# Attention and expert layers on eight cores: the far mask by row groups, the heads' reciprocals in PSUM, and new orders of work

## The chip, the cores and the metric

The kernel runs on all eight cores of one Trainium2 chip. The metric is the device time of the slowest core in microseconds. The kernel before takes 102.22 us, the median of 3 runs (101.97 to 102.22).

## The reference, cut to what matters

The input is (4, 1024, 256). Two sublayers follow each other, each on a normalized input and with a residual:

```python
x = x + attn(layernorm(x))     # 16 heads of 16, 2 key/value heads, window of 64 positions around each query
x = x + ffn(layernorm(x))      # 16 experts of 256 x 256, all computed, gated by the top 6 of a softmax

scores = einsum('bgrsd,bgswd->bgrsw', qg, k_win)      # 64 keys for each query
out    = einsum('bgrsw,bgswd->bgrsd', softmax(scores), v_win)
out @ Wo + bo

gate = top-6 probabilities over their sum, 0 elsewhere
out  = sum over e of (x @ expert_w[e]) * gate[:, e]
```

Keys and values outside the sequence are zero before the window is cut, so they take part in the softmax with score 0.

## The kernel before, in words

Each core has 512 positions (half a sequence) and 32 more on either side. They are 4 tiles of 128; attention works in 8 units, unit k being tile k // 2 and key/value head k % 2. Then come 32 expert units M, unit k being tile k // 8 and the pair of experts 2 (k % 8) and the next. No loop runs over tiles: every engine works through a list of tags written out by hand (`PE_ORDER` for TensorE, `ACT_ORDER` for ScalarE, `DVE_ORDER` for VectorE, `POOL_ORDER` for GpSimd, `SP_ORDER` for the DMA queue). Every tag waits by semaphore for its inputs and for its buffers. An engine never passes over a tag that must wait. The tags and a tag's number:

- LA, LV, LP, LX: layer norm of row block k (statistics on VectorE, L592 to L600; the power on GpSimd, L424; `xn` on VectorE, L611). EX writes the edges of `exists` (L616). WK and WQ lay out weights. T and TC transpose x (L841) and copy it. K and Q are the projections (L848, L859), copied by VectorE and ScalarE.
- S (L876): scores of a unit, in the four banks of `a_ps`. VectorE then merges two diagonal blocks (S, L647, which needs `upper` from GpSimd's UP by way of VectorE's UP) and takes the maxima (SM, L654). MT transposes them and QM puts them into `qm` (L661).
- SF (L884 to L890): four matmuls put the far mask, -1e30 for keys outside a query's window, into the four banks, and ST (L898) adds the transposed scores on it, 16 matmuls of 32 rows. ScalarE takes the exponential (ST, L502) and its f16 part (PH, L508), GpSimd the rest (PL, L438).
- VT, V2: the values, as three bf16 parts. PV (L915, L916): the heads, with the sum of the probabilities as the 49th column. VectorE adds three parts (`osum`, L674), takes the reciprocal of the sums (`rden`, L676), both under the tag PV, and multiplies (PD, L683). OT transposes, WO (L927) multiplies by Wo.
- WO, WS, WA, XN: the residual and the second norm. X2T (L932) transposes; its fp32r part is ScalarE's, the remainder `x2_l` VectorE's (L707). LG (L940) are the router's logits; R 10 t + s are the ten steps of tile t's gate on VectorE, RE the exponential.
- E: expert e's weights as an fp32r part (ScalarE, L497) and a remainder (L642 on VectorE or L431 on GpSimd, whichever list has the tag). They are used by the M units (L953), six matmuls of 512 columns. An M is read by ScalarE and summed by GpSimd (k % 8 in 0, 1, 2, 4; L536, L449) or accumulated by VectorE (L735). BO adds the bias rows, MY, MA and the last M finish a tile, Y stores it.
- F: matmuls on a constant tile with no result.

Banks go round by lists made from `PE_ORDER`: `misc` (two banks, tags VT, MT, PV, OT, WO, X2T, LG), `a_ps` (S and SF in turn) and `e_ps` (K, Q, T, M); behind the last ST the units M take turns over six banks. A tag waits until the tag that had its bank before has been read. For PV that is the reciprocal (`o_rec`).

## Time and profile before

| | us |
|---|---|
| median of 3 runs | 102.22 |
| the profiled execution | 102.05 |
| its span on the slowest core (core 7) | 100.0 |
| spans of the eight cores | 98.6 to 100.0 |
| busy: TensorE, weight loads | 91.1, 71.0 |
| busy: VectorE, GpSimd, ScalarE | 68.6, 61.0, 49.4 |

The busy time of one engine says how much of the span it worked; the rows below are of core 7 and count from the start of its span. "idle before" is the time in which the engine stood before a group, with the engine that ended it. PE is TensorE, PEld its weight loads, DVE VectorE, ACT ScalarE, POOL GpSimd, SP the DMA queue's engine.

### The profile page before, as it was taken

Reading aid. Unit: us, or ns where it says so; the run is one execution under the profiler, and the core shown is the slowest. Engines: PE = TensorE matmul, PEld = TensorE weight load, DVE = VectorE, ACT = ScalarE, POOL = GpSimd, SP = SyncE. Lnnn points to the kernel's source line nnn. Section 1 sums busy time; section 2 is a strip of 40 time slices with the busy share of each in tenths; the row PEclk is TensorE's granted clock in tenths of the full one; section 3 lists DMA queues with packets and bytes.
Section 4 is the critical chain, followed back from the end, with each engine's and each line's share of the span. In section 5 each row is a group of like instructions: output and inputs, shape, how many; then the busy total and the mean of one; then the engine's idle time right before and its main releaser. Section 6 shows DMA issues by size and latency. Waiting matters only on the chain.

```text
span 100.0 us, 2536 instructions; the slowest of 8 cores (98.6 to 100.0 us)
## 1 busy us (share of the span) xinstructions
PE 91.1 (91%) x903; PEld 71.0 (71%) x903; DVE 68.6 (69%) x213; ACT 49.4 (49%) x104; POOL 61.0 (61%) x70
## 2 busy tenths in 40 slices
PE   5979887999979979999999999999989999999950
PEld 4748674777747747786788888888758888888840
DVE  5377597408982997988599992915478975855681
ACT  5003577899379969403987565110233470064200
POOL 6557470089959946990405799998554578005920
PEclk9999999999999999999999999999999999999999
DMA  2999997337427000000000000000000000000031
GB/s 61 142 262 243 315 308 285 67 148 216 118 95 216 0 3 7 0 7 0 0 0 10 0 0 0 0 0 0 0 0 0 7 0 0 0 27 26 0 105 52
DMA packets 3035, 6.80 MB, mean 68 GB/s; under 512 B 336, under 2 KB 1616, under 8 KB 3024
## 3 DMA queue, kind: packets, MB, share of 16 engines
q1 hardware_dynamic: 3024, 6.65, 23.2%
q8 instruction: 7, 0.11, 0.4%
q14 instruction: 4, 0.03, 0.1%
HBM read 6.12 MB, written 0.52 MB: 66 GB/s over the span
## 4 chain that ended last, share of the span: by engine, by line
PE 60%; DVE 14%; issue 7%; ACT 7%; POOL 6%; DMA 2%; DVEq 0%; POOLq 0%
PE a_ps L953 27%; PE e_ps L953 16%; PE a_ps L898 3%; PE misc L927 3%; POOL rstd L424 3%; DMA xh<-x_in 2%; ACT we_h L497 2%; ACT prob_h L508 2%; ACT prob L502 2%; POOL upper_f L418 2%; DVE o L683 2%; PE a_ps L876 2%; PE misc L921 2%; DVE qm L661 2%; DVE acc L735 1%
## 5 line engine op out<-in xcount | busy, mean ns | idle before, releaser
L438 POOL TENSOR_TENSOR prob_l<-prob,prob_h 128x1024 f16<-128x1024 f32 x8 | 17.4, 2184 | 5.9 <-ACT prob_h L508 5.8
L953 PE MATMUL a_ps<-we_h,x_h 128*128 128x512 f32 x40 | 16.4, 410 | 0.0
L953 PE MATMUL a_ps<-we_h,x_l 128*128 128x512 f32 x40 | 15.8, 395 | 0.0
L953 PE MATMUL a_ps<-we_l,x_h 128*128 128x512 f32 x40 | 15.7, 394 | 0.0
L449 POOL TENSOR_TENSOR acc_p<-acc_p,tmp 128x512 f32<-128x512 f32 x8 | 10.4, 1296 | 4.3 <-ACT tmp L536 3.9
L431 POOL TENSOR_TENSOR we_l<-we_raw,we_h 128x512 fp32r<-128x512 f32 x8 | 10.7, 1340 | 3.7 <-ACT we_h L497 3.7
L735 DVE SCALAR_TENSOR_TENSOR acc<-a_ps,gate,acc 128x256 f32<-128x256 f32 x18 | 8.7, 482 | 2.7 <-PE a_ps L953 2.3
L502 ACT ACTIVATE prob<-a_ps 128x1024 f32<-128x1024 f32 x8 | 8.2, 1023 | 4.5 <-PE a_ps L898 4.4
L449 POOL TENSOR_TENSOR acc_p<-tmp 128x512 f32<-128x512 f32 x4 | 5.2, 1299 | 8.5 <-ACT tmp L536 8.4
L536 ACT ACTIVATE tmp<-e_ps,gate 128x256 f32<-128x256 f32 x15 | 6.3, 471 | 7.3 <-POOL acc_p L449 6.7
L497 ACT ACTIVATE we_h<-we_raw 128x512 fp32r<-128x512 f32 x16 | 9.2, 634 | 0.0
L953 PE MATMUL e_ps<-we_h,x_h 128*128 128x512 f32 x22 | 9.2, 418 | 0.0
L953 PEld LDWEIGHTS a_ps<-we_h,x_l 128*128 128x128 f32 x40 | 7.5, 188 | 1.7
L953 PE MATMUL e_ps<-we_h,x_l 128*128 128x512 f32 x22 | 8.7, 395 | 0.0
L953 PE MATMUL e_ps<-we_l,x_h 128*128 128x512 f32 x22 | 8.7, 394 | 0.0
L953 PEld LDWEIGHTS a_ps<-we_l,x_h 128*128 128x128 f32 x40 | 7.5, 189 | 1.5
L953 PEld LDWEIGHTS a_ps<-we_h,x_h 128*128 128x128 f32 x40 | 7.5, 188 | 1.5
L508 ACT ACTIVATE prob_h<-prob 128x1024 f16<-128x1024 f32 x8 | 8.5, 1057 | 0.1
L859 PE MATMUL e_ps<-xT,wq 128*128 128x128 f32 (+1 forms) x48 | 8.3, 316 | 0.0
L647 DVE COPY_PREDICATED a_ps<-upper,a_ps 128x256 f32<-128x256 uint8 x8 | 3.4, 424 | 5.6 <-PE a_ps L876 5.5
L859 PEld LDWEIGHTS e_ps<-xT,wq 128*128 128x128 f32 x48 | 6.7, 191 | 0.7
L642 DVE TENSOR_TENSOR we_l<-we_raw,we_h 128x512 fp32r<-128x512 f32 x8 | 6.9, 878 | 0.0
(138 smaller groups left out, 199.5 us busy)
## 6 DMA issues: line engine op xcount, KB each, us to landing
we_raw<-ew SPq DMA_DIRECT2D x8, 512.0 KB, 5.3
x<-xr_in SPq DMA_DIRECT2D x1, 512.0 KB, 11.3
out<-y SPq DMA_DIRECT2D x4, 128.0 KB, 1.8
xh<-x_in SPq DMA_DIRECT2D x3, 128.0 KB, 3.5
xh<-x_in SPq DMA_DIRECT2D x1, 256.0 KB, 5.3
wo<-wo_in SPq DMA_DIRECT2D x1, 256.0 KB, 10.6
w<-w_in SPq DMA_DIRECT2D x1, 195.5 KB, 4.6
w<-w_in SPq DMA_DIRECT2D x1, 144.0 KB, 4.7
```

The source lines that it names most:

```text
L431: nc.gpsimd.tensor_tensor(we_l[:, k], we_raw[:, k], we_h[:, k].bitcast(F32), ALU.subtract).then_inc(e_low_pool, 1)
L438: nc.gpsimd.tensor_tensor(prob_l2[:, k % 2], prob2[:, k % 2], prob_h2[:, k % 2], ALU.subtract).then_inc(pl_pool, 1)
L449: nc.gpsimd.tensor_tensor(acc_p[:, :], tmp[:, 0, :] if a == 1 else acc_p[:, :], tmp[:, a % 2, :], ALU.add).then_inc(p_seq, 1)
L497: nc.scalar.activation(we_h[:, k], we_raw[:, k], ACT.Copy).then_inc(e_high, 1)
L502: nc.scalar.activation(prob2[:, k % 2].rearrange("p (s b n) -> p b s n", s=PER_TILE, b=RG), a_ps[:, :, 0:PER_TILE * P].rearrange("p b (s n ...
L508: nc.scalar.activation(prob_h2[:, k % 2], prob2[:, k % 2], ACT.Copy).then_inc(ph_done, 1)
L536: last = nc.scalar.activation(dst, unit_bank(k, h), ACT.Copy, scale=scale)
L642: nc.vector.tensor_tensor(we_l[:, k], we_raw[:, k], we_h[:, k].bitcast(F32), ALU.subtract).then_inc(e_low_dve, 1)
L647: nc.vector.copy_predicated(both[:, :, :, 0:QB], upper[:, :, :].rearrange("p (b s) n -> p b s n", b=RG), both[:, :, :, WINDOW:KEYS]).then_ ...
L735: nc.vector.scalar_tensor_tensor(out=dst, in0=unit_bank(k, h), scalar=scale, in1=before, op0=ALU.mult, op1=ALU.add).then_inc(acc_seq, 1)
L859: last = nc.tensor.matmul(eb[:, i * n:(i + 1) * n], wq[:, g, kc, j * P:(j + 1) * P], xT[:, kc, HALF + toks.start:HALF + toks.stop], start= ...
L953: last = nc.tensor.matmul(eb, x[:, c, toks], w[:, 2 * g:2 * g + 2, c, :], start=(n == 0), stop=(n == len(parts) - 1))
```

## The change

- Far mask: `far` becomes 128 x 2 x 128, one block of 128 columns for each half of a 64-query block, and SF becomes eight matmuls of 32 rows (row group b for bank b) and 128 columns, in two rounds over the four banks. GpSimd's UP is split: UP 0 writes `ident_b` and `upper_f`, UP 1 the mask, in eight selects of 32 x 256.
- The reciprocals go into 8 columns of the same PSUM bank as the heads (`inverses`), and PD reads them there. The bank is free for the next tag only after PD (`o_done`).
- New orders on GpSimd, ScalarE, VectorE and TensorE; the DMA queue's stays. Some places: on VectorE EX is ahead of LX 0, LA 2 ahead of WK, RW and E move, and `XN 1, E 6, R 3, E 4, X2T 1, LG 1` follow each other; on ScalarE WQ 1 is first; on GpSimd PL 6 and PL 7 come ahead of most of the expert sums; on TensorE SF 0 and ST 0 are ahead of T 2.

```diff
--- before.py
+++ after.py
@@ -89,45 +89,45 @@
     ("EL", 6), ("LANDED", 6), ("EL", 7), ("Y", 0), ("Y", 1), ("Y", 2), ("Y", 3),
 ]
 POOL_ORDER = [
...
+    ("LP", 0), ("LP", 1), ("UP", 0), ("LP", 2), ("UP", 1), ("LP", 3), ("E", 5), ("BO", 1), ("PL", 0), ("V2", 0), ("BO", 0), ("BO", 3), ("E", 3),
+    ("PL", 1), ("E", 1), ("V2", 1), ("PL", 2), ("PL", 3), ("V2", 2), ("WA", 0), ("E", 13), ("V2", 3), ("PL", 4), ("E", 7), ("PL", 5), ("WA", 1), ("E",
+    9), ("PL", 6), ("BO", 2), ("M", 1), ("PL", 7), ("WA", 2), ("M", 2), ("M", 4), ("E", 11), ("MY", 0), ("M", 9), ("E", 15), ("M", 10), ("M", 12),
+    ("MY", 1), ("WA", 3), ("M", 17), ("M", 18), ("M", 20), ("MY", 2), ("M", 25), ("M", 26), ("M", 28), ("MY", 3),
 ]
 ACT_ORDER = [
...
+    ("WQ", 1), ("TC", 0), ("WQ", 0), ("Q", 0), ("Q", 1), ("TC", 1), ("VT", 0), ("Q", 2), ("E", 5), ("RW", 0), ("ST", 0), ("PH", 0), ("TC", 2), ("VT",
+    1), ("E", 2), ("Q", 3), ("V2", 0), ("E", 3), ("ST", 1), ("E", 7), ("VT", 2), ("PH", 1), ("E", 9), ("E", 1), ("Q", 4), ("Q", 5), ("ST", 2), ("Q",
+    6), ("PH", 2), ("E", 0), ("Q", 7), ("VT", 3), ("V2", 1), ("E", 4), ("ST", 3), ("OT", 0), ("PH", 3), ("E", 8), ("V2", 2), ("E", 10), ("E", 11),
+    ("V2", 3), ("ST", 4), ("E", 13), ("PH", 4), ("OT", 1), ("X2T", 0), ("ST", 5), ("PH", 5), ("E", 6), ("E", 12), ("RE", 0), ("ST", 6), ("PH", 6),
+    ("OT", 2), ("X2T", 1), ("ST", 7), ("PH", 7), ("E", 14), ("E", 15), ("RE", 1), ("M", 0), ("M", 1), ("M", 2), ("M", 4), ("M", 8), ("M", 9), ("X2T",
+    2), ("M", 10), ("M", 12), ("RE", 2), ("OT", 3), ("M", 16), ("M", 17), ("X2T", 3), ("M", 18), ("RE", 3), ("M", 20), ("M", 24), ("M", 25), ("M",
+    26), ("M", 28),
 ]
 DVE_ORDER = [
...
+    ("LA", 0), ("LV", 0), ("LA", 1), ("LV", 1), ("EX", 0), ("LX", 0), ("LX", 1), ("LA", 2), ("WK", 0), ("TC", 0), ("UP", 0), ("K", 0), ("LV", 2),
+    ("LA", 4), ("LX", 2), ("LA", 3), ("S", 0), ("SM", 0), ("S", 1), ("LV", 3), ("SM", 1), ("QM", 0), ("LX", 3), ("LX", 4), ("VT", 0), ("K", 1), ("QM",
+    1), ("S", 2), ("SM", 2), ("E", 2), ("VT", 1), ("K", 2), ("QM", 2), ("VT", 2), ("S", 3), ("SM", 3), ("PV", 0), ("PD", 0), ("QM", 3), ("S", 4),
+    ("RW", 0), ("SM", 4), ("PV", 1), ("E", 0), ("PD", 1), ("VT", 3), ("QM", 4), ("S", 5), ("SM", 5), ("WO", 0), ("PV", 2), ("PD", 2), ("WS", 0),
+    ("WA", 0), ("QM", 5), ("PV", 3), ("XN", 0), ("S", 6), ("PD", 3), ("SM", 6), ("X2T", 0), ("QM", 6), ("WO", 1), ("WS", 1), ("S", 7), ("LG", 0),
+    ("SM", 7), ("PV", 4), ("WA", 1), ("PD", 4), ("R", 0), ("QM", 7), ("R", 1), ("PV", 5), ("PD", 5), ("R", 2), ("XN", 1), ("E", 6), ("R", 3), ("E",
+    4), ("X2T", 1), ("LG", 1), ("R", 10), ("R", 4), ("R", 5), ("R", 6), ("R", 7), ("R", 8), ("R", 9), ("R", 11), ("E", 10), ("WO", 2), ("E", 12),
+    ("E", 8), ("R", 12), ("R", 13), ("R", 14), ("R", 15), ("WS", 2), ("WA", 2), ("R", 16), ("M", 3), ("R", 17), ("R", 18), ("PV", 6), ("R", 19),
+    ("XN", 2), ("PD", 6), ("M", 11), ("M", 14), ("X2T", 2), ("PV", 7), ("PD", 7), ("LG", 2), ("R", 20), ("R", 21), ("R", 22), ("R", 23), ("R", 24),
+    ("R", 25), ("M", 6), ("R", 26), ("R", 27), ("M", 5), ("R", 28), ("M", 13), ("R", 29), ("WO", 3), ("WS", 3), ("WA", 3), ("E", 14), ("XN", 3), ("M",
+    22), ("X2T", 3), ("MA", 1), ("LG", 3), ("R", 30), ("R", 31), ("M", 21), ("R", 32), ("R", 33), ("R", 34), ("M", 19), ("MA", 0), ("R", 35), ("R",
+    36), ("R", 37), ("R", 38), ("R", 39), ("M", 15), ("MA", 2), ("M", 30), ("M", 29), ("M", 7), ("M", 27), ("M", 23), ("MA", 3), ("M", 31),
 ]
 PE_ORDER = [
     ("F", 0), ("F", 1), ("F", 2), ("F", 3), ("F", 4), ("F", 5), ("F", 6), ("F", 7), ("F", 8), ("F", 9), ("F", 10), ("F", 11), ("F", 12), ("F", 13),
...
+    ("T", 0), ("F", 14), ("F", 15), ("F", 16), ("K", 0), ("Q", 0), ("Q", 1), ("S", 0), ("T", 1), ("VT", 0), ("K", 1), ("S", 1), ("MT", 0), ("Q", 2),
+    ("SF", 0), ("ST", 0), ("T", 2), ("VT", 1), ("MT", 1), ("S", 2), ("Q", 3), ("K", 2), ("SF", 1), ("ST", 1), ("Q", 4), ("MT", 2), ("VT", 2), ("S",
+    3), ("PV", 0), ("Q", 5), ("SF", 2), ("ST", 2), ("Q", 6), ("MT", 3), ("S", 4), ("Q", 7), ("PV", 1), ("VT", 3), ("SF", 3), ("ST", 3), ("OT", 0),
+    ("MT", 4), ("S", 5), ("WO", 0), ("PV", 2), ("SF", 4), ("ST", 4), ("MT", 5), ("F", 17), ("PV", 3), ("S", 6), ("F", 18), ("OT", 1), ("X2T", 0),
+    ("SF", 5), ("ST", 5), ("MT", 6), ("WO", 1), ("LG", 0), ("S", 7), ("PV", 4), ("M", 0), ("SF", 6), ("MT", 7), ("ST", 6), ("PV", 5), ("M", 1), ("OT",
+    2), ("SF", 7), ("X2T", 1), ("ST", 7), ("WO", 2), ("LG", 1), ("M", 2), ("M", 3), ("M", 11), ("M", 8), ("M", 4), ("M", 9), ("PV", 6), ("M", 14),
+    ("M", 10), ("X2T", 2), ("M", 12), ("M", 6), ("M", 5), ("PV", 7), ("M", 13), ("LG", 2), ("M", 17), ("M", 22), ("OT", 3), ("M", 18), ("WO", 3),
+    ("M", 16), ("M", 19), ("M", 21), ("X2T", 3), ("M", 15), ("LG", 3), ("M", 20), ("M", 25), ("M", 24), ("M", 29), ("M", 7), ("M", 30), ("M", 26),
+    ("M", 28), ("M", 27), ("M", 23), ("M", 31),
 ]
 
 M_RING = [tag for tag in PE_ORDER if tag[0] in ("VT", "MT", "PV", "OT", "WO", "X2T", "LG")]
@@ -194,7 +194,7 @@
         hot = sb("hot", [P, P], F32R)
         ident = sb("ident", [P, P], F32)
         ident_b = sb("ident_b", [P, P], BF16)
-        far = sb("far", [P, P], BF16)
+        far = sb("far", [P, SUB // QB, P], BF16)
         upper = sb("upper", [P, PER_GROUP, QB], U8)
         upper_f = sb("upper_f", [P, PER_GROUP, QB], BF16)
         expo = sb("expo", [P, 8], F32)
@@ -219,7 +219,7 @@
         prob2 = sb("prob2", [P, 2, PER_TILE * 512], F32)
         prob_h2, prob_l2 = sb("prob_h2", [P, 2, PER_TILE * 512], F16), sb("prob_l2", [P, 2, PER_TILE * 512], F16)
         osum = sb("osum", [P, 2, PER_TILE * PAIRS, HD], F32)
-        rden = sb("rden", [P, 2, PER_TILE * PAIRS], F32)
+        spare = sb("spare", [P, 8], F32)
         o = sb("o", [P, 2, PER_TILE, GROUPS, PAIRS, HD], F32)
         oT = sb("oT", [P, 2, P], F32)
 
@@ -255,7 +255,7 @@
         wq_laid, wk_laid = sem("wq_laid"), sem("wk_laid")
         e_high, e_low_dve, e_low_pool = sem("e_high"), sem("e_low_dve"), sem("e_low_pool")
         zeroed, hot_up, warm_up, wp_zero = sem("zeroed"), sem("hot_up"), sem("warm_up"), sem("wp_zero")
-        ones_up, ident_up, masks_up, upper_up = sem("ones_up"), sem("ident_up"), sem("masks_up"), sem("upper_up")
+        ones_up, ident_up, masks_up, far_up, upper_up = sem("ones_up"), sem("ident_up"), sem("masks_up"), sem("far_up"), sem("upper_up")
         ln1_stat, ln1_mv, ln1_ve, ln1_rstd = sem("ln1_stat"), sem("ln1_mv"), sem("ln1_ve"), sem("ln1_rstd")
         xn_ready, t_full, xT_act, xT_dve = sem("xn_ready"), sem("t_full"), sem("xT_act"), sem("xT_dve")
         q_full, q_done, k_full, k_done = sem("q_full"), sem("q_done"), sem("k_full"), sem("k_done")
@@ -290,6 +290,10 @@
         def heads_out(k, w):
 
             return misc_bank(("PV", k))[:, 0:PER_TILE * PAIRS * w].rearrange("p (a w) -> p a w", w=w)
+
+        def inverses(k):
+
+            return misc_bank(("PV", k))[:, PER_TILE * PAIRS * VW:PER_TILE * PAIRS * (VW + 1)]
 
         def grp(b):
             return slice(b * QB, (b + 1) * QB)
@@ -388,7 +392,7 @@
             nc.gpsimd.memset(ident[:, :], 0.0).then_inc(ones_up, 1)
             nc.gpsimd.memset(expo[:, :], -0.5).then_inc(ones_up, 1)
             nc.gpsimd.memset(ident_b[:, :], 0.0).then_inc(ones_up, 1)
-            nc.gpsimd.memset(far[:, :], 0.0).then_inc(ones_up, 1)
+            nc.gpsimd.memset(far[:, :, :], 0.0).then_inc(ones_up, 1)
             nc.gpsimd.memset(upper_f[:, :, :], 1.0).then_inc(ones_up, 1)
             pool.wait_ge(ones_up, 5)
             nc.gpsimd.affine_select(out=ident[:, :], in_=ident[:, :], compare_op=ALU.not_equal, fill=1.0, base=0,
@@ -399,25 +403,28 @@
 
             for tag in POOL_ORDER:
                 kind, k = tag
-                if kind == "UP":
+                if kind == "UP" and k == 0:
                     nc.gpsimd.affine_select(out=ident_b[:, :], in_=ident_b[:, :], compare_op=ALU.not_equal, fill=1.0, base=0,
                                             pattern=[[-1, P]], channel_multiplier=1).then_inc(masks_up, 1)
-                    for r in range(2):
-                        part = far[r * SUB:(r + 1) * SUB, :]
+                    for r in range(RG):
                         pool.wait_ge(masks_up, 1 + r)
-                        nc.gpsimd.affine_select(out=part, in_=part, compare_op=ALU.is_ge, fill=FAR, base=0,
-                                                pattern=[[1, P]], channel_multiplier=-1).then_inc(masks_up, 1)
-                    for r in range(2):
-                        part = far[r * SUB:(r + 1) * SUB, :]
-                        pool.wait_ge(masks_up, 3 + r)
-                        nc.gpsimd.affine_select(out=part, in_=part, compare_op=ALU.is_ge, fill=FAR, base=WINDOW - 1,
-                                                pattern=[[-1, P]], channel_multiplier=1).then_inc(masks_up, 1)
-                    for r in range(RG):
-                        pool.wait_ge(masks_up, 5 + r)
                         part = upper_f[grp(r), :, :]
                         nc.gpsimd.affine_select(out=part, in_=part, compare_op=ALU.is_gt, fill=0.0, base=0,
                                                 pattern=[[0, PER_GROUP], [-1, QB]], channel_multiplier=1).then_inc(masks_up, 1)
-                    pool.wait_ge(masks_up, 5 + RG)
+                    pool.wait_ge(masks_up, 1 + RG)
+                if kind == "UP" and k == 1:
+                    for r in range(RG):
+                        if r > 0:
+                            pool.wait_ge(far_up, r)
+                        part = far[grp(r), :, :]
+                        nc.gpsimd.affine_select(out=part, in_=part, compare_op=ALU.is_ge, fill=FAR, base=0,
+                                                pattern=[[-QB, SUB // QB], [1, P]], channel_multiplier=-1).then_inc(far_up, 1)
+                    for r in range(RG):
+                        part = far[grp(r), :, :]
+                        pool.wait_ge(far_up, RG + r)
+                        nc.gpsimd.affine_select(out=part, in_=part, compare_op=ALU.is_ge, fill=FAR, base=WINDOW - 1,
+                                                pattern=[[QB, SUB // QB], [-1, P]], channel_multiplier=1).then_inc(far_up, 1)
+                    pool.wait_ge(far_up, 2 * RG)
                 if kind == "LP":
                     lo, hi = LN1_GROUPS[k]
                     pool.wait_ge(ln1_ve, nth(DVE_ORDER, ("LV", k)))
@@ -620,7 +627,7 @@
                     nc.vector.tensor_tensor(rw[:, :, EXPERTS:2 * EXPERTS], chunks(w1[:, W_R:W1_ALL]), rw[:, :, 0:EXPERTS].bitcast(F32),
                                             ALU.subtract).then_inc(rw_ready, 1)
                 if kind == "UP":
-                    dve.wait_ge(masks_up, 5 + RG)
+                    dve.wait_ge(masks_up, 1 + RG)
                     nc.vector.tensor_copy(upper[:, :, :], upper_f[:, :, :]).then_inc(upper_up, 1)
                 if kind == "TC":
                     dve.wait_ge(t_full, nth(PE_ORDER, ("T", 0)))
@@ -668,12 +675,12 @@
                     if k >= 2:
                         dve.wait_ge(o_done, nth(DVE_ORDER, ("PD", k - 2)))
                     if k // GROUPS in WHOLE:
-                        nc.vector.reciprocal(rden[:, k % 2, :], heads_out(k, HD + 1)[:, :, HD]).then_inc(o_rec, 1)
+                        nc.vector.reciprocal(inverses(k), heads_out(k, HD + 1)[:, :, HD]).then_inc(o_rec, 1)
                     else:
                         part = heads_out(k, VW)
                         nc.vector.tensor_reduce(osum[:, k % 2, :, :], part[:, :, 0:3 * HD].rearrange("p a (s d) -> p a d s", s=3),
                                                 AX.X, ALU.add).then_inc(o_sum, 1)
-                        nc.vector.reciprocal(rden[:, k % 2, :], part[:, :, 3 * HD]).then_inc(o_rec, 1)
+                        nc.vector.reciprocal(inverses(k), part[:, :, 3 * HD]).then_inc(o_rec, 1)
                 if kind == "PD":
                     t, g = k // GROUPS, k % GROUPS
                     dve.wait_ge(o_rec, nth(DVE_ORDER, ("PV", k)))
@@ -681,7 +688,7 @@
                         dve.wait_ge(ot_full, nth(PE_ORDER, ("OT", t - 2)))
                     total = heads_out(k, HD + 1)[:, :, 0:HD] if t in WHOLE else osum[:, k % 2, :, :]
                     nc.vector.tensor_tensor(o[:, t % 2, :, g, :, :], total.rearrange("p (s a) d -> p s a d", s=PER_TILE),
-                                            rden[:, k % 2, :].rearrange("p (s a b) -> p s a b", s=PER_TILE, b=1).broadcast_to([P, PER_TILE, PAIRS, HD]),
+                                            inverses(k).rearrange("p (s a b) -> p s a b", s=PER_TILE, b=1).broadcast_to([P, PER_TILE, PAIRS, HD]),
                                             ALU.mult).then_inc(o_done, 1)
                 if kind == "WO":
                     dve.wait_ge(wo_full, nth(PE_ORDER, tag))
@@ -756,10 +763,7 @@
                 if kind == "MT":
                     pe.wait_ge(qm_done, nth(DVE_ORDER, ("QM", last[1])))
                 if kind == "PV":
-                    if last[1] // GROUPS in WHOLE:
-                        pe.wait_ge(o_done, nth(DVE_ORDER, ("PD", last[1])))
-                    else:
-                        pe.wait_ge(o_rec, nth(DVE_ORDER, last))
+                    pe.wait_ge(o_done, nth(DVE_ORDER, ("PD", last[1])))
                 if kind == "OT":
                     pe.wait_ge(oT_done, nth(ACT_ORDER, last))
                 if kind == "WO":
@@ -883,11 +887,12 @@
                     last.then_inc(mt_full, 1)
                 if kind == "SF":
                     wait_a(tag)
-                    pe.wait_ge(masks_up, 5)
-                    for b in range(RG):
-                        half = slice(b % 2 * SUB, (b % 2 + 1) * SUB)
-                        one = ident_b[half, half].rearrange("p (s n) -> p s n", s=1).broadcast_to([SUB, PER_TILE * SETS, SUB])
-                        nc.tensor.matmul(a_ps[:, b, 0:PER_TILE * P], far[half, :], one, start=True, stop=False)
+                    pe.wait_ge(far_up, 2 * RG)
+                    for h in range(SUB // QB):
+                        for b in range(RG):
+                            cols = a_ps[:, b, 0:PER_TILE * P].rearrange("p (a n) -> p a n", n=SUB)[:, :, h * QB:(h + 1) * QB]
+                            one = ident_b[grp(b), grp(b)].rearrange("p (a n) -> p a n", a=1).broadcast_to([QB, PER_TILE * SETS, QB])
+                            nc.tensor.matmul(cols, far[grp(b), h, :], one, start=(h == 0), stop=False)
                 if kind == "ST":
                     t, g = k // GROUPS, k % GROUPS
                     pe.wait_ge(qm_done, nth(DVE_ORDER, ("QM", k)))

```

## Rows read from the trace of the kernel before

**Rows 1.** Busy time by stage: stretch, length, PE busy, clock, DMA share, GB/s.

```profile
17.00:50.00 33.00, 31.23 (x534) 1.00 0.23 68
50.00:95.00 45.00, 44.55 (x229) 1.00 0.01 4
```

**Rows 2.** Timeline of PE: start, length, line, operation, idle before and its releaser.

```profile
28.41 0.44 PE L866 MATMUL misc<-ident,kst 128*128 128x128 f32 x2 [0.65 <-DVE qm L661]
...
37.14 0.41 PE L921 MATMUL misc<-ident,o 128*128 128x128 f32 x2 [0.68 <-DVE o L683]
...
47.70 0.44 PE L921 MATMUL misc<-ident,o 128*128 128x128 f32 x2 [0.30 <-DVE qm L661]
...
75.09 0.41 PE L921 MATMUL misc<-ident,o 128*128 128x128 f32 x2 [0.45 <-DVE o L683]
```

**Rows 3.** Timeline near 56 us; then two lines' lengths, min/median/max in ns.

```profile
56.19 1.30 POOL L449 TENSOR_TENSOR acc_p<-tmp 128x512 f32<-128x512 f32 x1 [0.67 <-ACT tmp L536]
56.32 1.72 DVE L642 TENSOR_TENSOR we_l<-we_raw,we_h 128x512 fp32r<-128x512 f32 x1
...
L683 DVE TENSOR_TENSOR o<-osum,rden x8: 280/292/1041, 26.5 to 73.9; 128x128 f32<-128x128 f32 x8
L661 DVE TENSOR_TENSOR qm<-misc,q x8: 403/414/425, 16.5 to 47.2; 128x256 f32<-128x256 f32 x8
```

**Rows 4.** Timeline of DVE, its last operation.

```profile
97.35 0.48 DVE L735 SCALAR_TENSOR_TENSOR y<-misc,gate,acc 128x256 f32<-128x256 f32 x1
```

**Rows 5.** The chain of waits: start, length, engine, tile, line, count.

```profile
28.84 0.32 PE a_ps L890 x4
29.17 0.66 PE a_ps L898 x16
...
42.83 0.52 PE a_ps L876 x32
...
93.62 1.39 PE e_ps L953 x6
```

**Rows 6.** Timeline of PE: first of PV 0's 16 matmuls, and what follows them.

```profile
23.26 0.19 PE L915 MATMUL misc<-v,prob_h 128*128 128x49 bf16 x1
...
23.75 0.59 PE L876 MATMUL a_ps<-kst,q 32*64 32x96 f32 x32
```

**Rows 7.** Timeline of POOL, two groups of selects of UP.

```profile
6.88 0.73 POOL L408 TENSOR_SCALAR_AFFINE_SELECT far<-far 64x128 bf16<-64x128 bf16 x2
...
8.54 1.96 POOL L418 TENSOR_SCALAR_AFFINE_SELECT upper_f<-upper_f 32x256 bf16<-32x256 bf16 x4
```

**Rows 8.** Start: tile w's first transfer and its landing; PE's K 0 and T 2.

```profile
L362 SPq DMA_DIRECT2D w<-w_in x1: 423/423/423, 1.7 to 1.7; - x1
...
DMA to landing us min/median/max: 4.6/4.7/4.7
...
8.03 1.10 PE L848 MATMUL e_ps<-xT,wk 128*128 128x256 f32 x4
...
15.89 0.70 PE L841 MATMUL e_ps<-ident,xn 128*128 128x128 f32 x4 [0.52 <-DVE kst L632]
```

**Rows 9.** Timeline of POOL at 48 and 63 us; the page's group of PH.

```profile
48.78 1.27 POOL L431 TENSOR_TENSOR we_l<-we_raw,we_h 128x512 fp32r<-128x512 f32 x1 [3.72 <-ACT we_h L497]
...
63.10 4.24 POOL L438 TENSOR_TENSOR prob_l<-prob,prob_h 128x1024 f16<-128x1024 f32 x2
...
L508 ACT ACTIVATE prob_h<-prob 128x1024 f16<-128x1024 f32 x8 | 8.5, 1057 | 0.1
```

**Rows 10.** Timeline of DVE, 46 to 48 us, and PE's first unit behind the attention.

```profile
46.20 0.56 DVE L674 TENSOR_REDUCE osum<-misc 128x128 f32<-128x384 f32 x1 [0.15 <-PE misc L916]
...
46.90 0.29 DVE L683 TENSOR_TENSOR o<-osum,rden 128x128 f32<-128x128 f32 x1
...
47.56 0.68 DVE L642 TENSOR_TENSOR we_l<-we_raw,we_h 128x512 fp32r<-128x512 f32 x1
...
50.28 0.59 PE L953 MATMUL a_ps<-we_h,x_h 128*128 128x512 f32 x1
```

32 rows, old and new, of tables (ACT_ORDER, DVE_ORDER, PE_ORDER, POOL_ORDER) are left out of this document.

## The prediction

> **What bounds the kernel now.** Start with busy time per engine by stage. On core 7, the slowest, TensorE is busy 31.2 of the 33 us from 17 to 50 and 44.6 of the 45 us from 50 to 95, always at the full clock (1.00, the 2.4 GHz level) [rows 1]. So after 17 us the time is the sum of TensorE's work, plus the holes in it, plus a tail. TensorE's timeline shows the holes: 0.65, 0.68, 0.30 and 0.45 us, each ended by VectorE, 2.1 us together [rows 2]. Next, what makes VectorE late: its timeline beside GpSimd's. An operation that reads only SBUF gets longer while a GpSimd tensor-tensor runs. A remainder of an expert (tag E) takes 0.68 us alone [rows 10] and 1.72 us when it meets a GpSimd sum that began 0.13 us before; the heads' product (PD) takes 0.29 at the median and 1.04 once, and that once made the 0.45 us hole. `qm`, with one operand in PSUM, never takes more than 0.42 in eight [rows 3]. The tail is VectorE's: 2.8 us from the end of TensorE's second last unit (95.01) to 97.83 [rows 4, 5].
>
> **The change, part by part.** The sum goes against the profiled execution (102.05 us, span 100.0, so 2.05 us around it); that is 0.17 below the median 102.22 of the runs.
>
> *Far mask (SF).* Before: 4 matmuls of 64 rows and 256 columns, 0.32 us in the chain of waits [rows 5], eight times. After: 8 of 32 rows and 128 columns; each group of four touches four different row groups and banks, so half the columns pass one after another (256 instead of 512). Nearest rows: 16 matmuls of PV, 16-bit and with a weight load each, in 0.49 us, 31 ns each with the change of step [rows 6]; 16 fp32 matmuls of ST, 32 rows, in 0.66, 41 ns each; 32 of S in 0.52, 16 ns each [rows 5]. The ends are 8 x 16 = 0.13 and 8 x 41 = 0.33; PV's pace, its change of step taken out (6 ns of the 31), gives 8 x 25 = 0.20. I take 0.20 (the type is PV's): 0.12 saved each, 0.96 us in all, ends +0.1 and -1.5. The row fits a modest gain. The Trainium skill (TensorE: Matmul & The Clock Gate, Measured speedup vs the span model) puts four 32-row matmuls at 3.07 times the speed of one after another; on 80 ns each with half the columns that would be 8 x 40 / 3.07, an estimated 0.10 us, and the sum would be 0.8 us lower.
>
> *Reciprocals in PSUM.* PD then has a PSUM operand and should behave like `qm`: 0.29 us always [rows 3]. Direct gain: the 0.45 us hole ahead of OT3. In the new order PV7 stands 4.7 us ahead of OT3 (M13, LG2, M17, M22 between), so this hole goes in any case: -0.45, nothing late behind it. Price: the PSUM bank of PV is held until PD, some 0.3 us longer. In the new ring of banks the followers are the next PV (PV1, PV3, PV5, PV7), each over 1.5 us of TensorE work behind, and OT0, X2T0, X2T1 and OT3, which stand at or behind an OT that waits for the same PD anyway: 0, ends 0 and +0.3. Writing and reading PSUM instead of SBUF: no row for the write; the reciprocal and PD together take 0.5 us now, and `qm` shows 0.13 more for twice PD's elements; ends -0.05 and +0.1 per head, eight times, behind other work: 0.
>
> *Masks on GpSimd.* The far mask took four selects at 0.43 us from start to start, `upper_f` takes four of 32x256 at 0.51. Now UP 0 keeps `ident_b` and `upper_f`, about 2.5 us, and UP 1 is eight selects of 32x256: 8 x 0.51 = 4.1 us [rows 7], 2.4 us more in all. UP 1 runs from about 11.35 to 15.4 us; SF0 then needs it and the maxima of S1, which come at 15.55: hidden, with 0.15 us of cover. Behind UP 1 in GpSimd's queue waits LP3 (15.4 to 16.15), for it LX3 and LX4 on VectorE, behind them K1 (VectorE, 17.4), and for K1 TensorE's T2. That is the first new wait: T2 at 17.45, 0.8 us after ST0's end.
>
> *Order at the start.* EX now stands ahead of LX0 and needs w0: issued at 1.7, landing 4.6 to 4.7 later, so 6.35 [rows 8]; LX0 moves from 5.67 to 6.66, T0 ends at 7.9, LA2 (0.66) and WK stand ahead of VectorE's xT copy, which ends at 8.8, and K0 moves from 8.03 to 8.9. WQ1 ahead of TC0 needs w1 (2.65 + 4.7 = 7.35): hidden. From there TensorE works through to S1. SF0 and ST0 (0.98 us of the old length) are now done before T2, so T2's fair mark is 15.89 + 0.98 = 16.87 [rows 5, 8]; it comes at 17.45: +0.6, its own SF saving of 0.12 in it.
>
> *17 to 38 us.* I went through the new orders with the starts and lengths of the rows. The waits that VT2 and K2 had (0.65 and some 0.4 in small ones) go; OT0 waits 0.55 for PD1, which stands behind E0. OT0 comes at 31.2; the old kernel with the same work done: 29.75 + 0.52 (S4) + 0.97 (Q7) + 0.33 (VT3) = 31.57, so -0.4 with four SF savings in it. OT1 waits for PD3, and that order is PV3, XN0, S6, PD3: about 0.75 us, as before (0.68). There is a race in it. XN0 reads only SBUF, and E13 on GpSimd becomes ready, by ScalarE's cast, at the same tenth of a microsecond (36.65). If GpSimd begins first XN0 waits 1.3 us, and OT1 with it: ends 0 and +1.3. At OT1: 37.75 against 37.14 + 0.52 = 37.66: +0.1.
>
> *38 to 51 us, where I expect the loss.* PL6 stood at 63 us, and GpSimd was idle around 47 (3.72 us before 48.78) [rows 9]. Now it follows E9 and runs as soon as its input is there. Let t be ST6's end on TensorE. ScalarE: ST6 and PH6, 1.0 us each, so PL6 is ready at t+2.1; it lasts 2.1 (two of them 4.24) [rows 9]. VectorE: PV5's product is there at t+0.5; sums and reciprocal 0.7, PD5 0.3 (from start to start, [rows 10]), XN1 until t+1.85, E6 until t+2.5. PL6 runs from then to t+4.65. E4, new at this place and SBUF-only, is ready at t+2.8 and must wait: until t+5.3; then x2's remainder of tile 1 (0.42) at t+5.75. TensorE: PV5 0.5, M1 1.4, OT2 0.35, SF7 0.2, X2T 0.37, ST7 0.66, WO2 0.8: it is at LG1 by t+4.3, LG1 needs that remainder, M2 stands behind it. A new hole of 1.45 us in pure TensorE time. In the old order only E6 stood there, with GpSimd idle [rows 9, 10], and LG1 began right behind ST7. A second race: R1 (SBUF only) against E9 on GpSimd, again within 0.1 us; lost, it delays PV5 and PD5 by 1.1 us, XN1 falls behind PL6, and the holes grow by 1.5: ends 0 and +1.5. Terms: +0.1 at OT1, three SF savings -0.36, the 0.30 hole gone, small ones -0.2, the new hole +1.45: +0.7 at M2 (51.0 against 50.28 [rows 10]).
>
> *51 us to the end.* Units of 1.39 us one after another [rows 5]. Bank reuse is covered by my walk, closest M12 behind M11 on VectorE (0.1 us). E8 for M4 stands at VectorE's E10, WO2, E12, E8 and races with GpSimd's first sum: 0 or +0.55, taken +0.25. OT3's hole -0.45. The tail keeps its form, MA3 now behind M23 instead of M29: 0. If MY3 were late here it would cost at most its 0.74 us; it ends 0.9 us earlier.
>
> **Sum.** +0.7 - 0.45 + 0.25 = +0.5 with both races won. The two races have ends 0 and +2.8; won or lost evenly they are worth 1.4, and since my walk adds small waits up rather than forgets them I take 0.75: +1.25. 102.05 + 1.25 = 103.3 us; its own range is 102.4 to 105.0.
>
> **Rivals.** (a) *The hole ahead of LG1 isn't there* (faster). None of these rows has VectorE held by a PL, whose output is f16; the held ones met fp32 operations [rows 3]. Against it: the PL reads two SBUF tensors like those. If E4 isn't held, or runs before PL6, 1.45 goes: 102.05 + 0.5 - 1.45 = 101.1; with the SF at its best end 100.5. It decides if E4 starts before PL6, at t+2.1. Chance 0.27. (b) *Both effects cancel*: part of the hole, no race lost: 101.8 to 102.35. Chance 0.12. (c) *Both races lost* (slower): R1 behind E9 and XN0 behind E13: 102.05 + 0.5 + 2.8 = 105.3. For it: GpSimd is asked to do its work at the first moment in both places. Against: each is a tie. Chance 0.11. (d) *The mask isn't faster*: 32-row matmuls at ST's 41 ns: 8 x 0.33, the 0.96 gone: 104.3. Against it: ST's matmuls are fp32. Chance 0.06. The forecast has 0.44.
>
> About 0.3% (0.3 us) is what a measurement of this kernel can tell from no change. Faster 0.27, same 0.12, slower 0.44 + 0.11 + 0.06 = 0.61. The range reaches into (a) and up to (c): 100.7 to 105.0.
>
> **What would show it.** Right: TensorE's timeline has a hole of over 1 us ahead of LG1 of tile 1 or its X2T, near 49 us, released by VectorE's x2 remainder or `xn`, and an E of VectorE of over 1.5 us beside a PL; SF from first to next near 0.20; PD never over 0.35; no hole ahead of OT3; K0 near 8.9 and T2 near 17.4. Wrong: M2 begins before 50 us, or the E of VectorE all take 0.68, or the holes after 17 us sum to less than 2 us.

## The result, and the profile after

The changed kernel takes **107.06 us** (median of 4 runs, 105.39 to 108.47) beside 102.14 for the kernel before: ratio **1.039**, 95% interval 1.027 to 1.052. Slower, as forecast, but by 4.9 us instead of 1.2, outside the range, and for another reason than the one given. Medians are of all runs, ratios leave out the runs over 1.5% above a kernel's fastest or with one die over 1% longer than the other at a lower clock (so the two can differ), and ranges and counts leave out the two runs, one each in experiments 2 and 7, in which a whole die stood at 0.83 to 0.89 of the clock.

Line numbers of the changed kernel: SF 895, ST 903, OT 926, LG 945, M 958 on TensorE; PD 690, XN 710, E 649, R's first step 568 on VectorE; E 438, PL 445 on GpSimd; RE 527 and ST 509 on ScalarE. In the kernels of the experiments the same lines stand some lines lower. A hole is a time in which TensorE stands idle. Two of its cores in the profiled run (span, mean granted TensorE clock):

```profile
core 1: 98.3 us, clock 0.999
...
core 3: 104.8 us, clock 0.966
```

Eight cores run the same program on their own data. Core 1 is 1.6 us shorter than the same core of the kernel before (99.9), core 3 is 5.8 longer than its own 99.0. Over the four runs 19 of 32 core executions have a mean clock under 0.99, and in each run one such core is the slowest. The page's clock row shows where:

```profile
PEclk9999999999999995569999999999999999999999
```

Three of 40 slices, near 39 to 47 us. Next TensorE on core 3 and core 1, first the rows with an idle time (in brackets, with its releaser), then busy time and granted clock by stretch. Core 3:

```profile
31.21 0.41 PE L926 MATMUL misc<-ident,o 128*128 128x128 f32 x2 [0.65 <-DVE o L690]
38.43 0.41 PE L926 MATMUL misc<-ident,o 128*128 128x128 f32 x2 [1.57 <-DVE o L690]
53.67 0.26 PE L945 MATMUL misc<-rw,x_h 128*128 128x32 f32 x1 [0.98 <-DVE x_l L714]
66.66 0.41 PE L937 MATMUL misc<-ident,xn 128*128 128x128 f32 x2 [0.59 <-DVE xn L710]
67.68 0.50 PE L958 MATMUL a_ps<-we_h,x_h 128*128 128x512 f32 x1 [0.61 <-DVE acc L742]
...
36.00:38.00 2.00, 0.86 (x33) 1.00 0.03 8
38.00:39.00 1.00, 0.57 (x7) 1.00 0.00 0
39.00:40.00 1.00, 1.00 (x27) 0.85 0.00 0
40.00:42.00 2.00, 2.00 (x8) 0.50 0.00 0
...
44.00:46.00 2.00, 2.00 (x15) 0.50 0.00 0
46.00:48.00 2.00, 2.00 (x29) 0.87 0.00 0
```

Core 1, and its first operation behind LG1:

```profile
37.54 0.41 PE L926 MATMUL misc<-ident,o 128*128 128x128 f32 x2 [1.57 <-DVE o L690]
48.73 0.37 PE L945 MATMUL misc<-rw,x_h 128*128 128x32 f32 x1
49.28 0.48 PE L958 MATMUL a_ps<-we_h,x_h 128*128 128x512 f32 x1
...
36.00:38.00 2.00, 0.46 (x4) 1.00 0.00 0
38.00:39.00 1.00, 1.00 (x28) 1.00 0.00 0
40.00:42.00 2.00, 2.00 (x56) 1.00 0.03 8
```

The hole of 1.57 us ahead of OT1 (before 0.68, [rows 2]) is on every core. Behind it the clock goes to 0.50, the 1.2 GHz level, for some 7 us on core 3 and for 3 to 4 us on cores 0, 4 and 7; on cores 1, 2, 5 and 6, with the same hole, it stays at 1.00. Core 3 against core 1: OT1 begins 0.89 us later (38.43 against 37.54, a late start), M2 4.83 later (54.11 against 49.28). Take away the 0.89 and the hole ahead of LG1 (0.98) and 2.96 are left for the half clock. The end is 6.5 later (last VectorE operation 102.20 against 95.68): 4.83, the holes of 0.59 and 0.61 near 67 us, and 0.5 in small ones. Those later holes are a second effect: half clock shifts TensorE's chain against the queues of the other engines.

The hole itself is the first of the two races that the prediction had left even: two operations on two engines that can start in either order. VectorE and GpSimd on core 3:

```profile
36.34 1.27 POOL L438 TENSOR_TENSOR we_l<-we_raw,we_h 128x512 fp32r<-128x512 f32 x1
...
36.56 1.19 DVE L710 TENSOR_SCALAR xn<-x,mv,rstd 128x256 f32<-128x256 f32 x1
...
38.01 0.27 DVE L690 TENSOR_TENSOR o<-osum,misc 128x128 f32<-128x128 f32 x1
```

E13 begins on GpSimd 0.22 us ahead of XN0, XN0 takes 1.19 instead of 0.41, and PD3, two places behind, comes that much later. On core 1 the same pair starts at 35.44 and 35.67.

What the change brings can be read on core 1. SF in its chain of waits, eight matmuls from first to next, and PD's durations (min/median/max in ns):

```profile
38.16 0.22 PE a_ps L895 x8
...
L690 DVE TENSOR_TENSOR o<-osum,misc x8: 272/286/288, 25.1 to 66.8; 128x128 f32<-128x128 f32 x8
```

0.22 us against 0.32 [rows 5], and no PD over 0.29 where one took 1.04 [rows 3]. The holes of 0.65, 0.30 and 0.45 us [rows 2] are gone; one of 0.66 us ahead of OT0 is new. Sum on core 1: the mask 8 x 0.10 = 0.80; holes gone 0.65 + 0.30 + 0.45 = 1.40; the longer hole ahead of OT1 -0.88 (0.69 before) and the new one -0.66; the waits ahead of T2 and earlier 0.64 (1.63 before, 0.99 after); the time from TensorE's last end to VectorE's last 0.21 (1.41 before, 1.20 after). Together 1.5 us; measured at the last VectorE operation 1.55 (97.23 before, 95.68 after).

### The profile page after: what moved, and what is told of

The parts are those of the page before. It is cut to its first block, busy times and chain, and to the rows that moved or that the text cites. A ratio compares the mean times of both kernels' runs of the same rounds, so it can differ in the third digit from the quotient of the medians.

```text
span 104.8 us, 2609 instructions; the slowest of 8 cores (98.3 to 104.8 us)
## 1 busy us (share of the span) xinstructions
PE 94.2 (90%) x935; PEld 73.1 (70%) x935; DVE 71.5 (68%) x213; ACT 49.4 (47%) x104; POOL 63.2 (60%) x74
## 4 chain that ended last, share of the span: by engine, by line
PE 65%; DVE 13%; issue 10%; POOL 4%; DMA 4%; SPq 1%; POOLq 0%; DVEq 0%
PE a_ps L958 25%; PE e_ps L958 14%; DMA w<-w_in 4%; PE misc L932 3%; PE e_ps L863 3%; PE a_ps L880 3%; PE misc L886 2%; PE misc L920 2%; PE a_ps L903 2%; DVE we_l L649 2%; PE misc L921 2%; POOL far L425 2%; POOL far L420 2%; DVE xn L710 1%; DVE acc L742 1%
## 5 line engine op out<-in xcount | busy, mean ns | idle before, releaser
L543 ACT ACTIVATE tmp<-a_ps,gate 128x256 f32<-128x256 f32 x21 | 8.6, 471 | 6.6 <-PE a_ps L958 3.8
L438 POOL TENSOR_TENSOR we_l<-we_raw,we_h 128x512 fp32r<-128x512 f32 x8 | 10.2, 1274 | 0.7 <-ACT we_h L504 0.7
L649 DVE TENSOR_TENSOR we_l<-we_raw,we_h 128x512 fp32r<-128x512 f32 x8 | 8.8, 1112 | 0.0
L448 POOL TENSOR_TENSOR rstd<-ve,expo 128x1 f32<-128x1 f32 x4 | 2.6, 644 | 10.1 <-DVE ve L705 10.1
L681 DVE TENSOR_REDUCE osum<-misc 128x128 f32<-128x384 f32 x8 | 4.4, 553 | 5.0 <-PE misc L921 5.0
L836 PE MATMUL misc<-hot 128*128 128x512 f32 x16 | 6.5, 564 | 1.1 <-DVE hot L548 1.1
```

The lines of the kernel that those rows point to most:

```text
L438: nc.gpsimd.tensor_tensor(we_l[:, k], we_raw[:, k], we_h[:, k].bitcast(F32), ALU.subtract).then_inc(e_low_pool, 1)
L543: last = nc.scalar.activation(dst, unit_bank(k, h), ACT.Copy, scale=scale)
L649: nc.vector.tensor_tensor(we_l[:, k], we_raw[:, k], we_h[:, k].bitcast(F32), ALU.subtract).then_inc(e_low_dve, 1)
L681: nc.vector.tensor_reduce(osum[:, k % 2, :, :], part[:, :, 0:3 * HD].rearrange("p a (s d) -> p a d s", s=3), AX.X, ALU.add).then_inc(o_sum, 1)
L836: nc.tensor.matmul(next_bank(n_step), hot[:, :], ones, start=True, stop=True)
```

## Experiments

**1. Fill the hole.** Five filler matmuls of 0.22 us each stand ahead of OT1.

```diff
-("S", 6), ("F", 18), ("OT", 1),                                   (TensorE)
+("S", 6), ("F", 18), ("F", 19), ..., ("F", 23), ("OT", 1),
```

> The changed kernel with five filler matmuls (tag F, 512 columns each, no result) ahead of OT1 in TensorE's order, in its hole of 1.57 us. Theory 1 (that hole is what drops TensorE's clock to half): no core shows a mean clock under 0.99, the spans are 98.3 to 99.5 us on all cores, and the time is 100.4 to 101.3 us. Theory 2 (the clock drops for another reason, such as the 32-row mask matmuls or the order elsewhere): some cores stay at a mean clock of 0.96 to 0.98 and the time stays at 105 to 108 us.

Measured: 102.61 us (101.39 to 105.26, 10 runs), beside 102.25 for before; 5 of 80 core executions under 0.99 instead of 19 of 32. The ratio 0.995 (0.992 to 0.998) is of the five runs in which every core stayed at 0.99 or more. Nothing was saved in TensorE's chain, the engine was only kept working, and 4.4 us came back: most of the loss is the clock's. Theory 1 had expected no core under 0.99 and at most 101.3 us; in half the runs one core still fell. In the profiled run it was core 0, with a hole ahead of T0; the other four have no trace:

```profile
8.39 1.11 PE L849 MATMUL misc<-ident,xn 128*128 128x128 f32 x4 [2.08 <-DVE xn L622]
...
8.00:10.00 2.00, 1.60 (x6) 0.56 0.99 273
10.00:12.00 2.00, 2.00 (x7) 0.59 0.97 324
12.00:14.00 2.00, 2.00 (x27) 1.00 1.01 302
```

EX, now ahead of LX0 on VectorE, waits for the first weights, and with it T0. When they land differs by core.

**2. Take out the race at OT1.** On GpSimd E13 moves behind PL4.

```diff
-("WA", 0), ("E", 13), ("V2", 3), ("PL", 4), ("E", 7),             (GpSimd)
+("WA", 0), ("V2", 3), ("PL", 4), ("E", 13), ("E", 7),
```

> The changed kernel with expert 13's remainder moved behind PL4 in GpSimd's order, so that XN0 on VectorE doesn't meet it. Theory 1: xn for tile 0 takes 0.41 instead of 1.19 us, the hole ahead of OT1 shrinks from 1.57 to 0.8 us, the clock stays at 1.00 on all or nearly all cores, and the time is 99.7 to 101 us. Theory 2: the hole shrinks just the same, but cores still drop and the time stays at 105 to 108 us.

Measured: 103.64 us, ratio 1.012 (1.008 to 1.016), over theory 1's 101 us, though no core execution is under 0.99 and OT1's hole is 0.74. All cores now have the hole that the prediction had put ahead of LG1. VectorE and GpSimd, core 1:

```profile
46.74 2.47 DVE L653 TENSOR_TENSOR we_l<-we_raw,we_h 128x512 fp32r<-128x512 f32 x1
49.13 0.41 DVE L718 TENSOR_TENSOR x_l<-misc,x_h 128x256 fp32r<-128x256 f32 x1
...
46.46 2.20 POOL L449 TENSOR_TENSOR prob_l<-prob,prob_h 128x1024 f16<-128x1024 f32 x1 [0.95 <-ACT prob_h L519]
```

PL6 starts 0.28 us ahead of E4, and E4 takes 2.47. On core 1 of the changed kernel itself E4 starts first and takes 0.68:

```profile
47.22 0.68 DVE L649 TENSOR_TENSOR we_l<-we_raw,we_h 128x512 fp32r<-128x512 f32 x1
...
47.63 2.25 POOL L445 TENSOR_TENSOR prob_l<-prob,prob_h 128x1024 f16<-128x1024 f32 x1 [2.36 <-ACT prob_h L515]
```

So the mechanism of the predicted hole is right, and the order of two starts 0.3 to 0.4 us apart decides it. That order hangs on the prediction's second race, R1 on VectorE against E9 on GpSimd. Core 1 of the changed kernel, then of this experiment:

```profile
43.99 1.28 POOL L438 TENSOR_TENSOR we_l<-we_raw,we_h 128x512 fp32r<-128x512 f32 x1
44.11 1.19 DVE L568 TENSOR_SCALAR ld<-lg,m 128x16 f32<-128x16 f32 x1
45.34 0.22 ACT L527 ACTIVATE le<-ld 128x16 f32<-128x16 f32 x1 [3.21 <-DVE ld L568]
45.46 1.01 ACT L509 ACTIVATE prob<-a_ps 128x1024 f32<-128x1024 f32 x1
...
43.91 0.22 DVE L572 TENSOR_SCALAR ld<-lg,m 128x16 f32<-128x16 f32 x1
44.20 1.30 POOL L442 TENSOR_TENSOR we_l<-we_raw,we_h 128x512 fp32r<-128x512 f32 x1
```

On ScalarE RE0, which reads R1's result, stands ahead of ST6 and PH6, and PL6 waits for PH6. R1 held by E9 therefore makes PL6 late (47.63 against 46.46), and E4 gets ahead of it. The profiled runs of the changed kernel and of the nine variants that leave E4, E9 and R1 in these places (experiments 1, 2, both of 4, the last two of 6, first, third and fourth of 7) agree on all 80 cores: on 67 R1 took 1.08 us or more, E4 0.68, and there is no hole; on 13 R1 took 0.23 or less, E4 2.46 or 2.47, and the hole is 0.88 to 0.99. In the changed kernel R1 is free only on core 3. On cores 0, 4 and 7, whose clock had fallen too, it is held and there is no hole.

**3. A longer hole in the old kernel.** Two runs on the kernel before that change nothing but VectorE's order: E4 ahead of PD3, and then E4 and E10.

```diff
-("PV", 3), ("PD", 3), ("XN", 0), ("QM", 5), ("E", 4), ("E", 10),  (VectorE, kernel before)
+("PV", 3), ("E", 4), ("PD", 3), ("XN", 0), ("QM", 5), ("E", 10),  (first run)
+("PV", 3), ("E", 4), ("E", 10), ("PD", 3), ("XN", 0), ("QM", 5),  (second run)
```

> The kernel before with one edit: expert 4's remainder (0.68 us) stands ahead of PD3 in VectorE's order. No work is added. Theory 1: the hole ahead of OT1 grows from 0.68 to about 1.35 us, some cores fall to a mean clock of 0.96 to 0.98, and the time is 104 to 107 us. If the hole must be longer than that to trip it, the time is 102.5 to 102.9 (the hole alone). Theory 2: no core falls; 102.2 to 102.9 us.

> The kernel before with E4 and E10 both ahead of PD3 on VectorE. It changes nothing but the length of the hole ahead of OT1: 0.68 in the kernel before, 1.11 with E4 alone; now 1.6 to 1.8 us. Theory 1 (a hole of about 1.6 us, wherever it comes from, drops the clock on some cores): two to five cores show 0.50 for some us behind 38 and end at 0.96 to 0.985; 104 to 108 us. Rival (the new code or its DMAs draw the clock down, the hole is only the place): all cores 0.99 to 1.00 and 103.0 to 103.5 us, which is the hole's own length.

Measured: with E4 alone 102.54 us, ratio 1.003 (1.002 to 1.005), hole 1.11, none of 80 core executions under 0.99. With both 107.37 us, ratio 1.047 (1.040 to 1.054), hole 1.71, 23 of 32 under 0.99. Core 2 of the second:

```profile
38.02 0.41 PE L925 MATMUL misc<-ident,o 128*128 128x128 f32 x2 [1.72 <-DVE o L687]
...
38.00:40.00 2.00, 1.98 (x25) 0.90 0.03 8
40.00:42.00 2.00, 2.00 (x7) 0.50 0.00 0
...
46.00:48.00 2.00, 2.00 (x54) 0.89 0.05 8
```

0.6 us more idle time cost 4.8 us more. Neither the new mask, nor the reciprocals, nor the new orders are in this kernel: a longer hole alone is enough to lower the clock.

**4. The orders without the new mask and reciprocals, and the old start.** First the kernel before with the new orders alone; then the version of experiment 1 with the old order at the start.

```diff
-("EX", 0), ("LX", 0), ("LX", 1), ("LA", 2), ("WK", 0), ("TC", 0), (VectorE, second run)
+("LX", 0), ("LX", 1), ("WK", 0), ("EX", 0), ("TC", 0), ("LA", 2),
-("WQ", 1), ("TC", 0), ("WQ", 0),                                  (ScalarE, second run)
+("TC", 0), ("WQ", 0), ("WQ", 1),
```

> The new orders alone: the kernel before (64-row far mask in four matmuls, reciprocals in SBUF) with all the orders of the changed kernel. Theory 1: the hole ahead of OT1 is there (1.3 to 1.6 us), some cores fall, 105 to 108 us. Theory 2 in its form that the 32-row mask matmuls cause the drop: no core falls and the time is 101 to 103 us.

> The changed kernel with the five filler products ahead of OT1 and, besides, the old order at the start: on VectorE LX0, LX1, WK0, EX0, TC0, LA2 and on ScalarE TC0, WQ0, WQ1. Theory 1 (the five-filler run still lost one core because EX0, now ahead of LX0, waited for the first weights: TensorE stood 2.08 us ahead of T0 on core 0 and its granted clock was 0.56 to 0.59 from 8 to 12 us): no hole over 1.2 us ahead of T0 on any core, every core at 0.99 or more, time 101.0 to 101.5 us, with a ratio of 0.988 to 0.993. Rival (the clock falls for another reason than the hole, and the start order is innocent): one core still at 0.97 to 0.98 in most runs, 101.4 to 103.

Measured: the orders alone 110.52 us, ratio 1.082 (1.076 to 1.087), every core execution under 0.99, hole ahead of OT1 3.64, all over what both theories expected: with both inputs of PD3 in SBUF two waits add up, XN0 takes 1.17 beside E13 and then PD3 2.14 beside PL4 (core 1). With the old start 101.76 us (101.08 to 104.05, 8 runs), ratio 0.993 (0.990 to 0.996), which is of the five runs without a fallen core. The long hole ahead of T0 is not in the profiled run (at most 1.12 us there), but 5 of 64 core executions are under 0.99, as many in proportion as with the new start (5 of 80), in three of eight runs, and repeated later (experiment 7) in four of five. So it is not shown that the old start keeps any core from falling, and a second place was still open.

**5. Both races taken out by order.** E13 behind PL4, E4 behind LG1, old start, no fillers.

> The changed kernel with both collisions taken out by order alone: E13 behind PL4 on GpSimd (so XN0 no longer meets it), E4 behind LG1's readers on VectorE (so that it can't be held by PL6 ahead of x2's remainder), and the old order at the start; no filler products. Theory 1 (what is left of the loss is E4 held 2.47 us by PL6): the holes ahead of LG1, X2T2 and the first M of tile 2 go, the one ahead of OT1 is 0.75, spans 98.0 to 98.8, 100.2 to 101.0 us, ratio 0.980 to 0.988. Rival (E4 is needed early, by M4 or the bank behind it): a hole of 0.5 to 1.5 us appears ahead of a later M and the time is 101.5 to 102.5.

Measured: 104.86 us (101.80 to 105.59, 4 runs), over both expectations. Both expected holes are gone, and two others have come: E4 is now late for its own user (1.12 us near 53), and ahead of OT0 there are 2.3 us on cores 0, 2 and 7, with the clock lowered behind them. Core 2, VectorE and GpSimd:

```profile
29.78 2.42 DVE L653 TENSOR_TENSOR we_l<-we_raw,we_h 128x512 fp32r<-128x512 f32 x1
...
29.54 2.12 POOL L449 TENSOR_TENSOR prob_l<-prob,prob_h 128x1024 f16<-128x1024 f32 x1
```

A third race, which the prediction had not seen: E0 stands between PV1 and PD1 and meets a PL. In GpSimd's list it is PL2; the expectations call it PL3. Experiment 7 shows where this race is decided.

**6. One part undone at a time.** New mask and reciprocals with the old orders (UP1 behind LP3, PD0 and PD4 a little earlier); then, on the version with fillers and old start, the old mask; then, on the same, the reciprocals in SBUF.

> The changed mask (32 rows) and the reciprocals in PSUM with the old orders; only UP1 is new behind LP3 and, so that the PSUM banks' ring doesn't lock, PD0 stands ahead of QM2 and PD4 ahead of VT3. Theory 1: the mask gives 8 x 0.10 = 0.8 us, PSUM reciprocals 0.45 us at OT3's hole, less up to 0.3 for PD0 and PD4 moved and bank reuse: 101.0 to 101.5 us, clock 0.99 to 1.00 on all cores, ratio 0.988 to 0.993. Rival (VectorE's product ends the holes of the old order whatever SF costs, so what TensorE saves becomes idle time): 101.9 to 102.3, with longer holes ahead of OT0 and OT1 than 0.65 and 0.68.

> The version with five filler products and the old start order (101.76 us), with the old far mask put back: 4 matmuls of 64 rows and 256 columns a unit; reciprocals in PSUM and new orders stay. Theory 1: the mask is worth 8 x (0.32 - 0.22) = 0.8 us of TensorE time wherever SF stands: spans 98.6 to 98.9 on cores without a lowered clock instead of 97.8, 102.3 to 102.7 us. Rival (VectorE ends the holes behind SF0 to SF3, so the first four savings only lengthen those): 0.4 us, 102.0 to 102.3.

> The same version (101.76 us) with the reciprocals back in SBUF; mask and orders of the changed kernel stay. Theory 1 (VectorE is held by GpSimd when both operands are in SBUF): PD3, which now starts 0.1 us behind PL4's start, takes 2.1 us instead of 0.28, the hole ahead of OT1 grows from 0.45 to over 2 us, and cores drop to 0.50 behind it: 105 to 110 us. Rival (where the reciprocals lie matters only for the 0.35 us the PSUM bank is held): 101.5 to 102.0.

Measured, old orders: 107.28 us, ratio 1.050 (1.046 to 1.053). It was slower than both expectations: SF0 waits 1.77 us for GpSimd's far mask, which stands behind LP3 here, MT2 1.15 for PD0, and PV3's filler 1.51 for PD2, both because the bank with the reciprocals is held until the product; and 26 of 32 core executions are under 0.99. So the new parts need new orders.

Old mask: 105.49 us, ratio 1.034 (1.029 to 1.039), which was outside both expectations: two of eight cores of the profiled run lost the E0 race (OT0's hole 2.18 and 2.22). Cores of full clock have a median span of 99.1 us against 98.4 with the new mask (98.5 on the same chip, experiment 7): 0.6 to 0.7 for the mask, near the 0.8 from the rows.

Old reciprocals: 106.39 us, ratio 1.027 (1.024 to 1.030), 24 of 32 core executions under 0.99, and OT1's hole is 2.50 to 2.52 on all eight cores of the profiled run. VectorE and GpSimd, core 7:

```profile
38.06 2.13 DVE L694 TENSOR_TENSOR o<-osum,rden 128x128 f32<-128x128 f32 x1
...
37.93 2.12 POOL L449 TENSOR_TENSOR prob_l<-prob,prob_h 128x1024 f16<-128x1024 f32 x1
```

In the changed kernel the same PD3 beside the same PL4 takes 0.27. The Trainium skill (SBUF — State Buffer, Who interferes with whom) says that a VectorE instruction with two SBUF inputs contends with a GpSimd instruction that reads SBUF, and one with at most one SBUF input, outside the two-port modes, doesn't, and that whoever issues first blocks the other for the whole instruction. The trace agrees: 2.13 with both inputs in SBUF, 0.27 with one in PSUM; and XN0, a `tensor_scalar` of the kind that may take both ports, is held too (1.19).

**7. A better order, and the third race.** PD3 ahead of XN0, without and with E4 moved between X2T1 and LG1; then, on the version with fillers and old start, E0 ahead of PV1, beside that version again on the same chip.

```diff
-("PV", 3), ("XN", 0), ("S", 6), ("PD", 3),                        (first and second run)
+("PV", 3), ("PD", 3), ("XN", 0), ("S", 6),
-("SM", 4), ("PV", 1), ("E", 0), ("PD", 1),                        (third run)
+("SM", 4), ("E", 0), ("PV", 1), ("PD", 1),
```

> The changed kernel with the old start order and, on VectorE, PD3 straight behind PV3, ahead of XN0 (order PV3, PD3, XN0, S6); no filler. Theory 1 (the lost race of XN0 against E13 costs only because PD3 stands behind it): the hole ahead of OT1 falls from 1.57 to under 0.3, X2T0 waits up to 0.5 for xn, no drop of the clock behind 38 us, spans 97.0 to 97.8, 100.0 to 101.0 us. Rival (one collision goes, the next comes: TensorE's chain is 1 us earlier against GpSimd's queue, so E4 meets PL6 or R1 meets E9): a hole of 1 us ahead of LG1, spans 98.2 to 99.5, 101 to 102.

> As the run with PD3 ahead of XN0, and E4 between X2T1 and LG1 on VectorE, so that x2's remainder never stands behind it. Theory 1: LG1 and X2T2 have no hole whatever PL6 does; 100.0 to 100.8 us. Rival (E4 is late for M4, as it was with E4 behind LG1: 1.12 us there): a hole of 0.3 to 1.1 us near 53 us and 101 to 102.

> The version with five filler products and the old start order, with E0 ahead of PV1 on VectorE. There it can no longer stand between PV1's reciprocal and PD1 and be held by PL3, which is what made holes of 2.2 to 2.4 us ahead of OT0, with the lowered clock behind them, on some cores of three runs. Theory 1: E0 is held by GpSimd's E1 until about 28.6 us, OT0's hole is 0.7 to 1.1 us on every core, never over 1.2; no core drops; 101.4 to 102.0 us with a spread of its runs under 0.8 us. Rival (the spread of the version came from somewhere else): a core at 0.96 to 0.985 in some runs as before and a spread of 2 us or more.

> The version with five filler products and the old start order once more, beside the run with E0 moved, on one chip. Theory 1 (E0 and PL3 begin within some tenths of a microsecond, so each core of each run wins or loses by chance): 101.0 to 101.8 where all win, 103 to 106 where a core loses, and such a core has a hole of 2.2 to 2.4 us ahead of OT0. Rival: as steady as the run with E0 moved, and 0.3 us faster.

Measured, PD3 first: 104.98 us, ratio 1.019 (1.013 to 1.026), over both expectations. OT1's hole is 0.27, and still core 0 falls to half clock right there. The stretch from OT1's hole to the fall, core 0, and core 1, which has the same idle time and doesn't fall:

```profile
35.00:38.00 3.00, 1.79 (x29) 1.00 0.00 0
38.00:40.00 2.00, 2.00 (x17) 0.54 0.00 0
...
35.00:38.00 3.00, 1.80 (x45) 1.00 0.03 5
38.00:40.00 2.00, 2.00 (x33) 1.00 0.00 0
```

Three holes (0.27, 0.37 ahead of X2T0, 0.57 ahead of SF5) sum to 1.21 us. So the longest hole doesn't decide alone, and whether a given core falls isn't settled by anything in the records. With E4 between X2T1 and LG1: 105.49 us (103.61 to 106.09); E4, held by PL6, is late for its user by 0.99, and cores 1 and 6 lost the race ahead of OT0 (2.36 on core 6).

E0 ahead of PV1: **101.37 us** (101.0 to 102.86, 10 runs), ratio **0.991** (0.988 to 0.994), beside 103.62 (101.65 to 104.83, 5 runs) for the version without that move; one of 80 core executions under 0.99 against 7 of 40. Theory 1 had expected none, and a spread under 0.8 us; without that core's run it is 0.92. The unmoved version's cores 4 and 3, VectorE's RW and E0, GpSimd's E1 and PL2 (on core 3 PL2 and PL3 in one row):

```profile
27.24 1.27 POOL L442 TENSOR_TENSOR we_l<-we_raw,we_h 128x512 fp32r<-128x512 f32 x1
27.37 1.20 DVE L631 TENSOR_TENSOR rw<-w,rw 128x32 fp32r<-128x32 f32 x1
29.39 2.12 POOL L449 TENSOR_TENSOR prob_l<-prob,prob_h 128x1024 f16<-128x1024 f32 x1
29.66 2.40 DVE L653 TENSOR_TENSOR we_l<-we_raw,we_h 128x512 fp32r<-128x512 f32 x1
...
26.83 0.18 DVE L631 TENSOR_TENSOR rw<-w,rw 128x32 fp32r<-128x32 f32 x1
26.91 1.27 POOL L442 TENSOR_TENSOR we_l<-we_raw,we_h 128x512 fp32r<-128x512 f32 x1
28.47 0.67 DVE L653 TENSOR_TENSOR we_l<-we_raw,we_h 128x512 fp32r<-128x512 f32 x1
29.27 4.22 POOL L449 TENSOR_TENSOR prob_l<-prob,prob_h 128x1024 f16<-128x1024 f32 x2
```

One program, one run, two cores: one has PL2 0.27 us ahead of E0 and pays 2.4 us and then the clock, the other has E0 0.80 ahead of PL2 and pays nothing. But the two part earlier, at RW and E1: on core 4 RW begins 0.13 us behind E1 and is held for 1.20, on core 3 it begins 0.08 ahead and takes 0.18, and E0 comes as much later or earlier. In the profiled runs of all eleven kernels that have the new orders with E0 in this place (88 cores) E0 took 2.30 us or more on ten cores, the same ten on which RW had taken 1.04 or more; on the other 78 neither was over 0.68. So the tie is RW's with E1, and not, as the expectations have it, one between E0 and the PL. With E0 ahead of PV1 OT0's hole is 0.46 to 0.96 on all eight cores of the profiled run; RW was held on none of them, so no trace shows what this order does where it is. This version is 0.9% under the kernel before; the changed kernel differs from it in three small things: fillers ahead of OT1, the old start, and E0 one place earlier.

## Why the prediction missed

- **The clock stays at 1.00: the step that failed.** The prediction read 1.00 in every stage of before [rows 1] and carried it on as a constant, without a reason. Every hole was priced at its own length, in the sum and in all rivals. Experiment 3 shows another price: going from 0.68 us of hole to 1.11 costs 0.3 us, going to 1.71 costs 5.2. As the time is that of the slowest of eight cores, one core that falls is enough. The fall and the later holes that follow it make 107 us out of what would be some 101 at full clock; no rival covered it.
- **The race of XN0 with E13 (0 or +1.3): mechanism right, taken at half.** It is lost on every core of the profiled run; E13 starts 0.22 us first. Lost, it adds 0.8 us and not 1.3 (XN0 1.19 instead of 0.41, hole 1.57 instead of some 0.75). The sum had a term for it, but only for the wait itself and not for the clock behind it.
- **The hole of 1.45 us ahead of LG1: missed on seven of eight cores.** M2 comes at 49.28 on core 1, which the prediction had named as the sign that it is wrong. E4 starts 0.41 us before PL6. Rival (a) described that, with its condition; it had 0.27. The hold itself is real (2.47 us in experiment 2, 2.46 on core 3), the hole 0.98 and not 1.45.
- **The race of R1 with E9 (0 or +1.5): the sign was wrong.** It is lost on seven of eight cores, and losing it is what takes the hole ahead of LG1 away. The walk let PL6 be ready 2.1 us behind ST6 on TensorE and left out RE0, which stands ahead of ST6 in ScalarE's list and waits for R1. With R1 held PL6 starts some 1.2 us later, and E4 is first. So the two terms excluded each other and were added up, in the sum and in rival (c): both races are lost on seven cores, and those span 98.3 to 100.2 us, where rival (c)'s 105.3 less the 2.05 around the span would be 103.3.
- **A race not seen: RW with E1, and through it E0 with PL2 ahead of OT0.** The hole there was put at 0.55 and is 0.66 in the profiled run; but in variants of the new orders it is 2.2 to 2.4 on some cores. The walk had gone through that place and priced E0 as 0.68.
- **SF: near.** 0.22 us where 0.20 was forecast, and the measurement decides against the 0.10 estimated beside it; 0.6 to 0.8 us in all instead of 0.96.
- **Reciprocals in PSUM: right in the new orders.** PD 0.29 at most, OT3's hole gone. Bank held longer: nothing here, 1.51 us with the old orders. Undone, it costs over 2 us at OT1, much more than the 0.45 credited, as PD3 now stands beside PL4.
- **Masks on GpSimd and start: near.** T2 at 17.26 on core 3 (17.45 forecast) with a wait of 0.64, no wait of SF0 for the mask. K0 at 8.71 there (8.9), but 7.94 on core 1: the row of one core's landing was taken for all, and experiment 1 shows a core with 2.08 us of wait for it and a lowered clock behind.
- **Tail (0):** 0.2 us shorter on core 1.
- **Sign.** Cores that kept the clock span 98.3 to 99.2 us in the profiled run, against up to 100.0 before; with the 2.05 us around the span that would be some 101.3 (an estimate from these rows), faster than before. The direction came out as forecast only through the clock, which the prediction did not have: that part is luck.

## What to carry to other kernels

Where TensorE's clock is at its full level, find the longest idle stretches and their neighbours first, and price a longer one not by its length but by what half clock behind it would cost; here five filler matmuls brought more (4.4 us) than any change of order without them. When an order is worked out, list each pair of a VectorE operation without a PSUM operand and a GpSimd operation that can start within half a microsecond of each other ahead of something that TensorE waits for, and follow what a lost tie delays through the lists of all engines, as a late start on GpSimd can turn the next tie round: on eight cores each order of starts can come up. Move a part and the ties behind it flip, so a change of order has to be timed over many runs, and read core by core.

## What the runs showed of the hardware

- The granted clock falls to 0.50 behind a hole of 1.57 us ahead of OT1 (19 of 32 core executions) and of 1.71 us (23 of 32), not behind 1.11 (0 of 80) or 0.74 (0 of 24; there the hole of 0.98 ahead of LG1 brings none either); and behind three holes of 0.27, 0.37 and 0.57 us on one core of a profiled run. The lengths are those of the profiled runs, taken for the others too. It stays there for 3 to 7 us in the changed kernel with TensorE busy all the time, and over 8 in the orders alone (core 6, granted 0.50 from 42 to 50 us). With the same hole at the same place some cores fall and some don't: even behind 2.51 and 2.52 us (old reciprocals) cores 1 and 7 keep it. The Trainium skill (TensorE: Matmul & The Clock Gate, HAM oscillation — how this bites in real kernels) describes a kernel whose waits between bursts of matmuls put it back to the half clock again and again; here the trace agrees that such waits bring the 1.2 GHz level, and no run here repeats it at every wait.
- VectorE behind a GpSimd operation that began first: E 0.68 becomes 2.30 to 2.55 beside a PL of 2.12 to 2.20, beside an E of 1.27 to 1.29 XN 0.41 becomes 1.19, a small RW 0.18 becomes 1.20 and an R1 0.22 becomes 1.19. Begun first, even by 0.4 us, E takes 0.68. A PL, whose output is f16, holds as the fp32 operations do.
- Eight 16-bit matmuls of 32 rows and 128 columns pass in 0.22 us, 27 ns each.
